# A fused eight-stage transformer kernel: first stage projected before its normalisation root, attention interior in another order

## The chip, the cores and the metric

The kernel runs on the 8 cores of one Trainium2 chip. Each core holds 2 of the 16 sequences (64 tokens each, 128 features), so 128 tokens, and runs the same program; no core talks to another. The metric is the device time of the slowest core in microseconds (us).

## The reference, cut to what matters

The input `x` and a context `ctx`, both (16, 64, 128), go through four blocks, with 16 heads of 8 features everywhere:

```
L0:  x += attn(ln(x), causal, rope) ;  x += cross(ln(x), ctx, rope) ;  x += gelu(ln(x) W1 + b1) W2 + b2
L1:  x += cross(ln(x), ln(ctx)) ;      x += silu(x W1 + b1) W2 + b2
L2:  the 10 best tokens of each sequence by a linear score are replaced with cross(x, ctx)
L3:  x += attn(ln(x)) ;  x += cross(ln(x), ln(ctx)) ;  x += mixture of 8 experts, top 2 (ln(x))
```

where an attention is `softmax(q k / sqrt(8)) v` with an output projection, and ln is a layer norm with gain and bias. The program names the six attentions sa0, ca0, ca1, ca2, sa3, ca3, the two MLPs ff0 and ff1, and the experts moe.

## The kernel before, in words

**Layout.** Activations lie features by tokens, 128x128 in f32, and every stage works on all 128 tokens at once; there is no loop over tiles. The five engines run instruction lists that were ordered by hand, one block for each engine, joined by counting semaphores. Each engine takes its list strictly in order. SP issues the weight DMAs (L281 to L298, x first, then the early table, sa0's weights, the late table, ca0's weights, and so on), and ScalarE issues three at its start (L400 to L402: sa0's query and key weights, the bias columns, ctx).

**A normalisation.** TensorE centres the features (a matmul with a centring matrix), ScalarE squares them (L418), TensorE sums a constant epsilon matmul (L834) and the squares (L839) into one PSUM tile, ScalarE takes Ln and then Exp with -0.5 (L412, L414), which is called the root. In sa0, VectorE multiplies gain and root in and adds the bias (`features`, L599, L601); only then are keys and queries projected (L1003, L1005, L842, L844), rotated by VectorE (`rope_biased`, L604 to L606), and keys spread over four slots by ScalarE (L475) and GpSimd (L348). In later stages the queries are projected from centred features and multiplied with the root after that (L702, L720, L754).

**An attention's interior** (`attention`, L950). TensorE writes the scores of four banks (two per sequence, `score`, L873) on top of a bias or a mask written before (`bias_scores`, L861; L1017). VectorE takes row maxima of each bank (L615) and subtracts them for banks 0, 2, 3 (L621); ScalarE does it for bank 1 in four pieces (L443). TensorE transposes each bank (L961), ScalarE takes the exponentials (L451), and between transposes TensorE does side work for later stages (`between`). Then for each sequence TensorE sums denominators and weighs values (L970, 16 instructions each). VectorE inverts the two denominators (L645, `normalize`), multiplies (heads_out, L653), and TensorE makes the output projection (L824, L826, L828), which `join_heads` issues after the bias matmul of the next stream (L817, `open_join`). ca2 also builds a mask of chosen tokens, and there the second sequence's denominator is already inverted on ScalarE by Ln and Exp (L523, L525). GpSimd prepares spread keys (L344), gains (L326), a rotated query bias (L360 to L362) and the stream with its bias (L335).

`keep_warm` (L803) issues dummy bf16 matmuls on zeros: 12 at the start, 2 and 8 in the first normalisation, 4, 2, 2 before the joins of ca1, sa3, ca3, and others that stay.

Of the kernel before, what the change touches and what calls it, by code (L numbers as in the profile page):

```python
# [1259 lines left out]
```

## Time and profile before

| | |
|---|---|
| median of 3 runs | 91.27 us (91.23 to 94.04) |
| the profiled execution | 90.39 us |
| its span on the slowest core (core 1) | 88.2 us |
| spans of the 8 cores | 87.5 to 88.2 us |
| busy, share of the span | TensorE 89%, weight loads 70%, VectorE 49%, ScalarE 54%, GpSimd 23% |

The span runs from the core's first to its last instruction; the execution's own time has 2.2 us more around it. Start times in rows are us from the span's start. TensorE's share counts pipelined matmuls, so it is not the share of its peak. Every f32 matmul shows as two instructions.

### The profile page before, as it was taken

Reading aid. Unit: us, or ns where it says so; the run is one execution under the profiler, and the core shown is the slowest. Engines: PE = TensorE matmul, PEld = TensorE weight load, DVE = VectorE, ACT = ScalarE, POOL = GpSimd, SP = SyncE. Lnnn points to the kernel's source line nnn. Section 1 sums busy time; section 2 is a strip of 40 time slices with the busy share of each in tenths; the row PEclk is TensorE's granted clock in tenths of the full one; section 3 lists DMA queues with packets and bytes.
Section 4 is the critical chain, followed back from the end, with each engine's and each line's share of the span. In section 5 each row is a group of like instructions: output and inputs, shape, how many; then the busy total and the mean of one; then the engine's idle time right before and its main releaser. Section 6 shows DMA issues by size and latency. Waiting matters only on the chain.

```text
span 88.2 us, 2485 instructions; the slowest of 8 cores (87.5 to 88.2 us)
## 1 busy us (share of the span) xinstructions
PE 78.4 (89%) x1006; PEld 62.0 (70%) x1006; DVE 43.2 (49%) x148; ACT 47.7 (54%) x145; POOL 19.9 (23%) x39
## 2 busy tenths in 40 slices
PE   6997799788999998989879797999899899999980
PEld 4557568565789983758648573777467699998980
DVE  2014697646673336561397549863765255211220
ACT  0540656431736961796757232913361888885750
POOL 3270635870007037007003920002000000000000
PEclk9999999999999999999999999999999999999999
DMA  0889999999997100000000000000000000000001
GB/s 21 142 237 306 310 261 296 286 313 364 312 357 305 59 7 0 0 7 0 0 0 0 7 0 0 0 7 0 0 0 7 0 0 0 0 0 7 0 0 33
DMA packets 2907, 8.04 MB, mean 91 GB/s; under 512 B 712, under 2 KB 1616, under 8 KB 2640
## 3 DMA queue, kind: packets, MB, share of 16 engines
q1 hardware_dynamic: 2464, 7.66, 28.2%
q10 hardware_dynamic: 432, 0.23, 0.9%
q8 instruction: 8, 0.13, 0.6%
q14 instruction: 3, 0.02, 0.1%
HBM read 7.82 MB, written 0.07 MB: 89 GB/s over the span
## 4 chain that ended last, share of the span: by engine, by line
PE 63%; DVE 17%; DMA 7%; ACT 3%; issue 3%; POOL 2%; SPq 1%; DVEq 0%
PE ps_s L1119 8%; PE ps_s L961 8%; DMA late_sb<-in_late 7%; PE ps_s L970 6%; DVE row_max L615 5%; PE ps_k L1129 4%; PE ps_q L1129 4%; PE ps_s L873 3%; PE ps_k L839 2%; PE ps_s L861 2%; PE ps_x L817 2%; PE ps_x L826 2%; DVE shifted L621 2%; DVE rden L645 2%; PE ps_q L842 2%
## 5 line engine op out<-in xcount | busy, mean ns | idle before, releaser
L552 ACT ACTIVATE hid_e<-ps_s,moe_cols_sb 128x128 f32<-128x128 f32 x32 | 11.4, 367 | 3.0 <-PE ps_s L1119 1.0
L1119 PE MATMUL ps_s<-feat,moe_sb 128*128 128x128 f32 x64 | 12.0, 277 | 0.3 <-DVE feat L601 0.3
L961 PE MATMUL ps_s<-ident,shifted 128*128 128x128 f32 x48 | 9.3, 292 | 2.3 <-DVE shifted L621 2.1
L443 ACT ACTIVATE shifted<-ps_s,row_max 128x64 f32<-128x64 f32 x24 | 5.6, 315 | 9.8 <-DVE row_max L615 9.8
L615 DVE TENSOR_REDUCE row_max<-ps_s 128x4 f32<-128x256 f32 x24 | 9.0, 416 | 3.2 <-PE ps_s L873 3.2
L451 ACT ACTIVATE probs_t<-ps_s 128x256 f32<-128x256 f32 x24 | 8.7, 386 | 3.0 <-PE ps_s L961 3.0
L1119 PEld LDWEIGHTS ps_s<-feat,moe_sb 128*128 128x128 f32 x64 | 9.5, 192 | 0.6 <-DVE feat L601 0.6
L405 ACT ACT_TABLE_LOAD x6 | 7.7, 1283 | 2.2 <-issue 2.1
L645 DVE RECIPROCAL rden<-ps_s 128x64 f32<-128x64 f32 x11 | 6.1, 558 | 4.5 <-PE ps_s L970 4.4
L961 PEld LDWEIGHTS ps_s<-ident,shifted 128*128 128x128 f32 x48 | 5.2, 144 | 4.3 <-DVE shifted L621 3.1
L873 PE MATMUL ps_s<-keys,queries 32*64 32x256 f32 x96 | 6.5, 384 | 1.3 <-DVE queries L606 0.5
L803 PE MATMUL ps_s<-zeros 128*32 128x256 bf16 x37 | 6.4, 328 | 0.9 <-POOL zeros L314 0.9
L621 DVE TENSOR_TENSOR shifted<-ps_s,row_max 128x256 f32<-128x256 f32 x18 | 6.9, 413 | 0.0
L418 ACT ACTIVATE squares<-ps_x 128x128 f32<-128x128 f32 x6 | 1.7, 278 | 9.1 <-PE ps_x L826 8.0
L1129 PE MATMUL ps_q<-moe_sb,hid_e 128*128 128x128 f32 x32 | 6.3, 278 | 0.0
L1129 PE MATMUL ps_k<-moe_sb,hid_e 128*128 128x128 f32 x32 | 5.9, 280 | 0.0
L873 PEld LDWEIGHTS ps_s<-keys,queries 32*64 32x64 f32 x96 | 3.4, 131 | 3.4 <-ACT keys L475 0.8
L335 POOL TENSOR_SCALAR stream_next<-stream,cols_sb 128x128 f32<-128x128 f32 x3 | 1.8, 606 | 16.7 <-DVE stream L577 16.7
L803 PEld LDWEIGHTS ps_s<-zeros 128*32 128x32 bf16 x37 | 3.7, 112 | 2.3 <-POOL zeros L314 0.9
L970 PE MATMUL ps_s<-probs_t,late_sb 128*32 128x64 f32 x192 | 5.2, 225 | 0.0
L970 PE MATMUL ps_s<-probs_t,values 128*32 128x64 f32 x192 | 4.9, 219 | 0.0
L1129 PEld LDWEIGHTS ps_q<-moe_sb,hid_e 128*128 128x128 f32 x32 | 4.9, 192 | 0.0
(214 smaller groups left out, 149.9 us busy)
## 6 DMA issues: line engine op xcount, KB each, us to landing
moe_sb<-in_moe_w SPq DMA_DIRECT2D x2, 2048.0 KB
w_sb<-in_weights SPq DMA_DIRECT2D x4, 320.0 KB, 10.0
mlp_sb<-in_mlp_w SPq DMA_DIRECT2D x2, 512.0 KB, 9.1
w2t_sb<-in_w2t SPq DMA_DIRECT2D x1, 256.0 KB, 6.2
w_sb<-in_weights SPq DMA_DIRECT2D x1, 256.0 KB, 8.6
w_sb<-in_weights SPq DMA_DIRECT2D x1, 192.0 KB, 5.1
late_sb<-in_late SPq DMA_DIRECT2D x1, 152.0 KB, 6.0
w_sb<-in_weights ACTq DMA_DIRECT2D x1, 128.0 KB, 3.0
```

What stands on the lines that cost most here:

```text
L405: nc.scalar.preload_act_table_set(name)
L451: nc.scalar.activation(probs_t[:, b], both, ACT.Exp, scale=SCALE).then_inc(probs_ready, 1)
L552: nc.scalar.activation(hid_e[:, e % 2, c, :], ps_s[:, c, 0:P], ACT.Gelu, bias=moe_cols_sb[:, i:i + 1]).then_inc(expert_active, 1)
L615: v.tensor_reduce(row_max[:, b], scores[b % STRIPS], AX_X, ALU.max, negate=(b == ACT_BANK)).then_inc(row_max_ready, 1)
L621: v.tensor_tensor(shifted[:, b].rearrange("p (t k) -> p t k", t=SLOTS), scores[b % STRIPS], most, ALU.subtract).then_inc(shift_done, 1)
L645: v.reciprocal(rden[:, s], ps_s[:, s * STRIPS, 0:SEQ]).then_inc(den_inverted, 1)
L803: mm(bank[0:BLOCK_F, WARM_N:2 * WARM_N], zeros16[:, :].broadcast_to([P, BLOCK_F]), zeros16[:, :].broadcast_to([P, WARM_N]), start=True, st ...
L873: ins = mm(ps_s[h * SEQ:(h + 1) * SEQ, s * STRIPS + g, 0:SLOTS * SEQ], queries[r, s], keys[r, a, s].rearrange("p t k -> p (t k)"), start=n ...
L961: ins = nc.tensor.transpose(ps_s[:, b, at:at + HALVES * SEQ], shifted[:, b, j * BLOCK:(j + 1) * BLOCK], ident[:, :])
L970: ins = mm(ps_s[k * BLOCK_F:(k + 1) * BLOCK_F, s * STRIPS + (what is not None), 0:SEQ], cells[:, h * HALF_F:h * HALF_F + BLOCK_F], probs_t ...
L1119: mm(ps_s[:, c, 0:P], moe1_sb[:, e, c * P:(c + 1) * P], feat[:, :], start=True, stop=True).then_inc(expert_hidden, 1)
L1129: ins = mm(ps_e[e % 2][:, 0:D], hid_e[:, e % 2, c, :], moe2_sb[:, e, c, :], start=(c == 0), stop=(c == CH - 1))
```

## The change

- **First stage.** Keys and queries of sa0 are projected from the centred features with the gain multiplied in (VectorE, one instruction), ahead of the root. The layer norm's bias goes through the weights in four one-column matmuls and is added to the projection biases. VectorE multiplies cosine and sine with the root (`rooted_angles`), then for keys and for queries one product of 256 columns and one reduction over three parts, the third of which is the rotated bias. GpSimd makes the rotated query bias, the features for the values (`feat_a`, `feat`), and both turned weights; its clearing of `values` is split in two, one half ahead of the turned weights. Causal table and bias columns change places between the early and late loads; the early table goes out on ScalarE's queue and the bias columns on SP's. ScalarE makes the bf16 mask.
- **Interior.** ScalarE shifts bank 0 instead of bank 1; the order of transposes is 1, 0, 2, 3; the row maxima of banks 2 and 3 are one reduction; side work stands right after the scores, after two transposes, and after the weighing. Denominators come first, in half groups as exponentials become ready, then the values. ScalarE inverts the second denominator in all attentions except sa0, and heads_out is made one sequence at a time.
- **Epsilon matmuls.** ca0's L834 is issued ahead of its query projection, ca1's ahead of ff0's output matmuls.
- **Query bias.** In ca1 and ca3 the bias matmuls of the second sequence stand between the scores of the first and of the second.
- Dummy matmuls: 8 at the start, none at the first square, 6 at the first root, 0, 1, 1 before the joins of ca1, sa3, ca3. Side work of ScalarE and GpSimd is moved accordingly (ca0's key sum goes to GpSimd and its folded query weights to ScalarE).

The diff, cut to its core:

```diff
-ACT_BANK = 1
+ACT_BANK = 0
+ORDER = (1, 0, 2, 3)
+DEN_BANK, O_BANK = (1, 2), (0, 3)
...
-WARM = {"start": 12, "first square": 2, "first root": 8}
-WARM_HEADS = {"sa0": 0, "ca0": 0, "ca1": 4, "ca2": 0, "sa3": 2, "ca3": 2}
+WARM = {"start": 8, "first root": 6}
+WARM_HEADS = {"sa0": 0, "ca0": 0, "ca1": 0, "ca2": 0, "sa3": 1, "ca3": 1}
...
+    zeros_first = values[:, 0:3].rearrange("p a b t f -> p (a b t f)")
+    zeros_last = values[:, 3:].rearrange("p a b t f -> p (a b t f)")
+    pool.memset(zeros_first, 0.0).then_inc(zeros_made, 1)
     pool.wait_ge(qk_loaded, 16)
-    pool.tensor_copy(as_halves(turned_weight("sa0", "q")), turned(weight("sa0", "q"))).then_inc(q_turned, 1)
-    pool.memset(values[:, :, :, :, :].rearrange("p a b t f -> p (a b t f)"), 0.0).then_inc(zeros_made, 1)
+    for which in "kq":
+        pool.tensor_copy(as_halves(turned_weight("sa0", which)), turned(weight("sa0", which))).then_inc(sa0_turned, 1)
+    pool.memset(zeros_last, 0.0).then_inc(zeros_made, 1)
+    pool.wait_ge(early_loaded, 16)
+    pool.wait_ge(first_biases, 1)
+    pool.wait_ge(cols_loaded, 16)
+    pool.tensor_scalar(roped_bias[:, 0], table("cos"), small("sa0", "bq"), None, ALU.mult)
+    link(pool.tensor_scalar(roped_bias[:, 1], table("sin"), small("sa0", "bqr"), None, ALU.mult))
+    pool.tensor_tensor(rope_q[:, 2], both(roped_bias[:, 0]), both(roped_bias[:, 1]), ALU.add).then_inc(query_bias_roped, 1)
...
-    pool.wait_ge(early_loaded, 16)
+    pool.wait_ge(first_copied, 1)
+    pool.wait_ge(root_ready, 1)
+    pool.tensor_tensor(feat_a[:, :], centred_sb[:, :], root[:, :], ALU.mult).then_inc(pool_feat_a, 1)
+    pool.wait_ge(pool_feat_a, 1)
+    pool.tensor_scalar(feat[:, :], feat_a[:, :], col("sa0", "b"), None, ALU.add).then_inc(feat_ready, 1)
     pool.wait_ge(keys_roped, 1)
-    pool.tensor_tensor(keys[:, 0, :, ACT_SLOTS:SLOTS, :], spread(rope_k[:, 2].rearrange("p s q -> p (s q)"), SLOTS - ACT_SLOTS), slots(ACT_SLOTS), ALU.mult).then_inc(keys_pool_spread, 1)
+    pool.tensor_tensor(keys[:, 0, :, ACT_SLOTS:SLOTS, :], spread(rope_k[:, 3].rearrange("p s q -> p (s q)"), SLOTS - ACT_SLOTS), slots(ACT_SLOTS), ALU.mult).then_inc(keys_pool_spread, 1)
...
-    sp.dma_start(early_sb[:, :], early).then_inc(early_loaded, 16)
+    sp.dma_start(cols_sb[:, :], cols).then_inc(cols_loaded, 16)
-    act.dma_start(cols_sb[:, :], cols).then_inc(cols_loaded, 16)
+    act.dma_start(early_sb[:, :], early).then_inc(early_loaded, 16)
...
+    def invert(name):
+        a = ATTNS.index(name)
+        act.wait_ge(den_ready, SEQS_CORE * (a + 1))
+        nc.scalar.activation(den_logs[:, :], ps_s[:, DEN_BANK[1], 0:SEQ], ACT.Ln).then_inc(den_logged, 1)
+        act.wait_ge(den_logged, a)
+        nc.scalar.activation(rden[:, 1], den_logs[:, :], ACT.Exp, scale=-1.0).then_inc(act_den_inverted, 1)
...
-    exponentials("ca1", range(BANKS))
+    exponentials("ca1", ORDER)
+    raw_keys("ca2")
+    invert("ca1")
     load_set("silu_and_others")
-    raw_keys("ca2")
...
+        def scores(b):
+            return ps_s[:, b, 0:SLOTS * SEQ].rearrange("p (t k) -> p t k", t=SLOTS)
+        def subtract_max(b):
+            dve.wait_ge(row_max_ready, (BANKS - 1) * a + min(b + 1, BANKS - 1))
+            most = row_max[:, b].rearrange("p (t k) -> p t k", k=1).broadcast_to([P, SLOTS, SEQ])
+            v.tensor_tensor(shifted[:, b].rearrange("p (t k) -> p t k", t=SLOTS), scores(b), most, ALU.subtract).then_inc(shift_done, 1)
+        for b in range(STRIPS):
+            dve.wait_ge(scores_ready, BANKS * a + b + 1)
+            v.tensor_reduce(row_max[:, b], scores(b), AX_X, ALU.max, negate=(b == ACT_BANK)).then_inc(row_max_ready, 1)
+        subtract_max(1)
+        if name == "ca2":
+            choose()
+        dve.wait_ge(scores_ready, BANKS * (a + 1))
+        both = ps_s[:, STRIPS:BANKS, 0:SLOTS * SEQ].rearrange("p b (t k) -> p b t k", t=SLOTS)
+        v.tensor_reduce(row_max[:, STRIPS:BANKS], both, AX_X, ALU.max).then_inc(row_max_ready, 1)
+        subtract_max(2)
+        subtract_max(3)
     def copy_folds(count, folds, smalls):
...
+        invert(0)
+        if name == "sa0":
+            invert(1)
+            copy_folds(1, (), (5, 3))
+            dve.wait_ge(den_inverted, inverted[0])
+            dve.wait_ge(o_ready, SEQS_CORE * (a + 1))
+            v.tensor_tensor(heads_out[:, :, :], ps_s[:, 0:BANKS:BANKS - 1, 0:SEQ], rden[:, :, :], ALU.mult).then_inc(o_normed, 1)
+            return
         dve.wait_ge(den_inverted, inverted[0])
+        if name == "ca2":
+            dve.wait_ge(chosen_used, 1)
+            v.tensor_tensor(rden_chosen[:, 0], rden[:, 0], ps_u[:, P:P + SEQ], ALU.mult).then_inc(den_chosen, 1)
+            dve.wait_ge(den_chosen, 1)
+        dve.wait_ge(o_ready, SEQS_CORE * a + 1)
+        v.tensor_tensor(heads_out[:, 0], ps_s[:, O_BANK[0], 0:SEQ], rden_chosen[:, 0] if name == "ca2" else rden[:, 0], ALU.mult)
         dve.wait_ge(o_ready, SEQS_CORE * (a + 1))
-        v.tensor_tensor(heads_out[:, :, :], ps_s[:, 1:BANKS:STRIPS, 0:SEQ], by[:, :, :], ALU.mult).then_inc(o_normed, 1)
+        if name == "ca2":
+            v.scalar_tensor_tensor(o_chosen[:, :], not_chosen[:, SEQ:P], 1.0, ps_s[:, O_BANK[1], 0:SEQ], ALU.subtract, ALU.mult).then_inc(o_chosen_made, 1)
+            dve.wait_ge(o_chosen_made, 1)
+            dve.wait_ge(act_den_inverted, a)
+            v.scalar_tensor_tensor(heads_out[:, 1], o_chosen[:, :], -1.0, rden[:, 1], ALU.mult, ALU.mult).then_inc(o_normed, 1)
...
+    def rope_first(n, ps, parts, dst):
+        v.tensor_tensor(parts[:, 0:2], ps.rearrange("p (t s q) -> p t s q", t=2, s=SEQS_CORE), rooted_angles[:, :, :, :], ALU.mult).then_inc(first_products, 1)
+        dve.wait_ge(first_products, n + 1)
+        return v.tensor_reduce(dst, parts[:, 0:3].rearrange("p t s q -> p (s q) t"), AX_X, ALU.add)
...
+    dve.wait_ge(squared, 1)
+    v.tensor_scalar(centred_sb[:, :], ps_centred, col("sa0", "g"), None, ALU.mult).then_inc(first_copied, 1)
+    dve.wait_ge(first_smalls, 2)
+    first = COLS.index(("sa0", "sbk"))
+    v.tensor_tensor(small_sb[:, 0:4], ps_u[:, 0:4], cols_sb[:, first:first + 4], ALU.add).then_inc(first_biases, 1)
     dve.wait_ge(early_loaded, 16)
+    dve.wait_ge(first_biases, 1)
+    link(v.tensor_scalar(rope_k[:, 0], angles("cos"), small("sa0", "bk"), None, ALU.mult))
+    v.scalar_tensor_tensor(rope_k[:, 2], angles("sin"), small("sa0", "bkr"), rope_k[:, 0], ALU.mult, ALU.add)
+    wait_root("sa0")
+    at, width = EARLY["cos"][0], 2 * SEQ
+    v.tensor_tensor(rooted_angles[:, :, :, :], early_sb[:, at:at + width].rearrange("p (t o q) -> p t o q", t=2, o=1).broadcast_to([P, 2, SEQS_CORE, SEQ]),
+                    root[:, :].rearrange("p (o s q) -> p o s q", o=1, s=SEQS_CORE).broadcast_to([P, 2, SEQS_CORE, SEQ]), ALU.mult).then_inc(angles_rooted, 1)
+    dve.wait_ge(angles_rooted, 1)
     dve.wait_ge(k_projected, 1)
-    rope_biased("sa0", "k", ps_k[:, P:3 * P], rope_k, rope_k[:, 2]).then_inc(keys_roped, 1)
+    rope_first(0, ps_s[:, 0, 0:2 * P], rope_k, rope_k[:, 3].rearrange("p s q -> p (s q)")).then_inc(keys_roped, 1)
     dve.wait_ge(q_projected, 1)
-    rope_biased("sa0", "q", ps_q, rope_q, queries[:, :, :]).then_inc(queries_ready, 1)
+    dve.wait_ge(query_bias_roped, 1)
+    rope_first(1, ps_q[:, 0:2 * P], rope_q, queries[:, :, :].rearrange("p s q -> p (s q)")).then_inc(queries_ready, 1)
     shift("sa0")
-    copy_folds(1, ((folded_sb[:, 0, :], fold_a), (as_halves(folded_sb[:, 1, :]), turned(fold_a))), (1, 3))
     dve.wait_ge(k_projected, 2)
     dve.wait_ge(keys_act_spread, 1)
     dve.wait_ge(keys_pool_spread, 1)
-    rope_biased("ca0", "k", ps_k[:, P:3 * P], rope_k, rope_k[:, 2]).then_inc(keys_roped, 1)
+    v.scalar_tensor_tensor(rope_k[:, 0], by_seq(ps_k[:, P:2 * P]), col("ca0", "bk"), angles("cos"), ALU.add, ALU.mult)
+    v.scalar_tensor_tensor(rope_k[:, 1], by_seq(ps_k[:, 2 * P:3 * P]), col("ca0", "bkr"), angles("sin"), ALU.add, ALU.mult).then_inc(keys_roped, 1)
...
+            if s == 1 and name in ("ca1", "ca3"):
+                bias_scores(name, (1,))
...
+        between(name, "scored")
+        for n, b in enumerate(ORDER):
+            if n == 2:
+                between(name, "half turned")
             if b == ACT_BANK:
                 pe.wait_ge(act_shift_done, a + 1)
             else:
-                pe.wait_ge(shift_done, (BANKS - 1) * a + b + (b < ACT_BANK))
+                pe.wait_ge(shift_done, (BANKS - 1) * a + b)
             for j in range(PAIRS):
                 at = SLOTS * SEQ + j * BLOCK
                 ins = nc.tensor.transpose(ps_s[:, b, at:at + HALVES * SEQ], shifted[:, b, j * BLOCK:(j + 1) * BLOCK], ident[:, :])
             ins.then_inc(scores_turned, 1)
+            if n == 2:
+                if name == "sa0":
+                    pe.wait_ge(late_loaded, 16)
+                pe.wait_ge(probs_ready, BANKS * a + 1)
+                weigh(name, None, 0, (2, 3))
+        pe.wait_ge(probs_ready, BANKS * a + 2)
+        weigh(name, None, 0, (0, 1)).then_inc(den_ready, 1)
+        pe.wait_ge(probs_ready, BANKS * a + 3)
+        weigh(name, None, 1, (0, 1))
+        pe.wait_ge(probs_ready, BANKS * a + 4)
+        weigh(name, None, 1, (2, 3)).then_inc(den_ready, 1)
         pe.wait_ge(values_ready, VALUED.index(name) + 1)
         for s in range(SEQS_CORE):
-            pe.wait_ge(probs_ready, BANKS * a + (s + 1) * STRIPS)
...
+            weigh(name, values, s, range(BLOCKS)).then_inc(o_ready, 1)
+        between(name, "last")
         if name == "ca3":
             pe.wait_ge(folds_copied, 1)
         else:
...
         if name == "ca0":
             pe.wait_ge(w_loaded["ff0"], 32)
-            pe.wait_ge(values_ready, VALUED.index("ca1") + 1)
+            pe.wait_ge(keys_raw_ready, 1)
             fold_hidden_bias((0, 1))
         keep_warm(WARM_HEADS[name], ps_q)
         join_heads(name)
...
+    open_variance()
     pe.wait_ge(centre_made, 1)
     pe.wait_ge(x_loaded, 16)
     mm(ps_centred, centre[:, :], x_first[:, :], start=True, stop=True).then_inc(centred_ready, 1)
-    keep_warm(WARM["first square"], ps_s[:, 3])
-    variance("sa0")
+    pe.wait_ge(cols_loaded, 16)
+    pe.wait_ge(qk_loaded, 16)
+    mm(ps_u[:, 0:1], weight("sa0", "k"), col("sa0", "b"), start=True, stop=True)
+    mm(ps_u[:, 2:3], weight("sa0", "q"), col("sa0", "b"), start=True, stop=True).then_inc(first_smalls, 1)
+    close_variance("sa0")
+    pe.wait_ge(sa0_turned, 2)
+    mm(ps_u[:, 1:2], turned_weight("sa0", "k"), col("sa0", "b"), start=True, stop=True)
+    mm(ps_u[:, 3:4], turned_weight("sa0", "q"), col("sa0", "b"), start=True, stop=True).then_inc(first_smalls, 1)
+    pe.wait_ge(first_copied, 1)
+    mm(ps_s[:, 0, 0:P], weight("sa0", "k"), centred_sb[:, :], start=True, stop=True)
+    mm(ps_s[:, 0, P:2 * P], turned_weight("sa0", "k"), centred_sb[:, :], start=True, stop=True).then_inc(k_projected, 1)
+    project_queries(weight("sa0", "q"), centred_sb[:, :], turned_weight("sa0", "q"))
     keep_warm(WARM["first root"], ps_s[:, 3])
-    pe.wait_ge(qk_loaded, 16)
-    pe.wait_ge(feat_ready, 1)
-    mm(ps_k[:, P:2 * P], weight("sa0", "k"), feat[:, :], start=True, stop=True)
-    pe.wait_ge(k_turned, 1)
-    mm(ps_k[:, 2 * P:3 * P], turned_weight("sa0", "k"), feat[:, :], start=True, stop=True).then_inc(k_projected, 1)
-    pe.wait_ge(q_turned, 1)
-    project_queries(weight("sa0", "q"), feat[:, :], turned_weight("sa0", "q"))
     pe.wait_ge(w_loaded["sa0"], 16)
     fold_output("sa0", fold_b)
     fold_bias("sa0", "bo", 0).then_inc(small0_made, 1)
     pe.wait_ge(ctx_loaded, 16)
+    pe.wait_ge(first_biases, 1)
     mm(ps_u[:, 0:P], centre[:, :], ctx_sb[:, :], start=True, stop=True)
+    pe.wait_ge(feat_ready, 1)
     project_values("sa0", feat, ps_u[:, P:2 * P])
     pe.wait_ge(mask_made, 1)
+    pe.wait_ge(first_products, 1)
...
+    pe.wait_ge(biases_ready, 2)
+    open_variance()
```

## Rows read from the trace of the kernel before

**Rows 1.** The chain of waits, in time: start us, us, what
```profile
2.09 6.02 DMA late_sb<-in_late
...
18.58 0.22 PE ps_k L834 x2
```
**Rows 2.** Timeline: first row maximum and output projection of each attention, in order
```profile
11.12 0.75 DVE L615 TENSOR_REDUCE row_max<-ps_s 128x4 f32<-128x256 f32 x2 [0.83 <-PE ps_s L873]
...
16.96 0.46 PE L824 MATMUL ps_u<-heads_out,w_sb 128*128 128x128 f32 x2 [0.46 <-DVE heads_out L653]
...
20.83 0.76 DVE L615 TENSOR_REDUCE row_max<-ps_s 128x4 f32<-128x256 f32 x2 [0.75 <-PE ps_s L873]
...
25.97 0.49 PE L826 MATMUL ps_x<-heads_out,woc_sb 128*128 128x128 f32 x2
...
34.10 0.76 DVE L615 TENSOR_REDUCE row_max<-ps_s 128x4 f32<-128x256 f32 x2 [0.75 <-PE ps_s L873]
...
39.25 0.49 PE L828 MATMUL ps_u<-heads_out,w_sb 128*128 128x128 f32 x2 [0.36 <-DVE heads_out L653]
...
44.80 0.76 DVE L615 TENSOR_REDUCE row_max<-ps_s 128x4 f32<-128x256 f32 x2
...
50.27 0.49 PE L826 MATMUL ps_x<-heads_out,woc_sb 128*128 128x128 f32 x2
...
54.15 0.75 DVE L615 TENSOR_REDUCE row_max<-ps_s 128x4 f32<-128x256 f32 x2
...
59.15 0.49 PE L826 MATMUL ps_x<-heads_out,woc_sb 128*128 128x128 f32 x2
...
62.37 0.75 DVE L615 TENSOR_REDUCE row_max<-ps_s 128x4 f32<-128x256 f32 x2 [0.83 <-PE ps_s L873]
...
67.18 0.49 PE L826 MATMUL ps_x<-heads_out,woc_sb 128*128 128x128 f32 x2
```
**Rows 3.** Timeline of the first stage
```profile
3.66 0.77 PE L997 MATMUL ps_x<-x_first,centre 128*128 128x128 f32 x2
...
4.53 0.28 ACT L418 ACTIVATE squares<-ps_x 128x128 f32<-128x128 f32 x1 [1.13 <-PE ps_x L997]
...
9.93 0.36 DVE L606 TENSOR_TENSOR queries<-rope_q 128x128 f32<-128x128 f32 x1
...
10.43 1.09 PE L873 MATMUL ps_s<-keys,queries 32*64 32x256 f32 x16 [0.52 <-DVE queries L606]
```
**Rows 4.** Timeline inside ca1's attention
```profile
34.89 0.93 ACT L443 ACTIVATE shifted<-ps_s,row_max 128x64 f32<-128x64 f32 x4 [1.93 <-DVE row_max L615]
...
36.62 0.66 PE L961 MATMUL ps_s<-ident,shifted 128*128 128x128 f32 x4
...
37.71 1.16 DVE L645 RECIPROCAL rden<-ps_s 128x64 f32<-128x64 f32 x2 [1.13 <-PE ps_s L970]
...
37.81 0.43 PE L970 MATMUL ps_s<-probs_t,late_sb 128*32 128x64 f32 x16
```
**Rows 5.** Timeline around ca2's second denominator and its stream
```profile
49.07 0.22 ACT L523 ACTIVATE den_logs<-ps_s 128x64 f32<-128x64 f32 x1 [0.55 <-PE ps_s L970]
...
49.26 0.45 POOL L392 TENSOR_TENSOR stream_next<-kept,chosen_bias 128x128 f32<-128x128 f32 x1
...
49.67 0.22 DVE L649 TENSOR_TENSOR rden_chosen<-rden,ps_u 128x64 f32<-128x64 f32 x1 [0.35 <-ACT rden L525]
```
**Rows 6.** Groups of instructions of VectorE: count, busy us, mean ns, idle before
```profile
L712 DVE COPY w2c_sb<-ps_q 128x512 f32<-128x512 f32 x1 | 0.7, 681 | 0.0
...
L606 DVE TENSOR_TENSOR rope_k<-rope_k 128x128 f32<-128x128 f32 x2 | 0.6, 292 | 0.1
```
**Rows 7.** Groups of instructions of GpSimd, same columns
```profile
L348 POOL TENSOR_TENSOR keys<-rope_k,early_sb 128x256 f32<-128x256 f32 x1 | 0.6, 612 | 3.5 <-DVE rope_k L606 3.5
...
L367 POOL TENSOR_TENSOR ctx_hat<-ctx_centred,ctx_root 128x128 f32<-128x128 f32 x1 | 0.5, 453 | 0.0
```
**Rows 8.** Stretches: length, busy of each engine, granted clock (PEclk), DMA share, GB/s
```profile
4.90:10.40 5.50, 4.42 (x39) 3.47 (x38) 2.66 (x10) 2.17 (x9) 1.99 (x3) 1.00 0.99 299
```

More of the change, by code:

```diff
@@ L89 @@
 EARLY, LATE, _at = {}, {}, 0
-for _n, _w in (("slot", SLOTS), ("cos", SEQ), ("sin", SEQ)):
+for _n, _w in (("slot", SLOTS), ("cos", SEQ), ("sin", SEQ), ("causal", SEQ)):
     EARLY[_n] = (_at, _w)
@@ L94 @@
 _at = 0
-for _n, _w in (("causal", SEQ), ("ones", 3 * HALF_F), ("fold", SEQ), ("before", SEQ), ("before8", EXPERTS * EXPERTS)):
+for _n, _w in (("ones", 3 * HALF_F), ("fold", SEQ), ("before", SEQ), ("before8", EXPERTS * EXPERTS)):
     LATE[_n] = (_at, _w)
@@ L460, in _ @@
             load_set("natural_log_exp_and_others")
-            act.wait_ge(sums_made, 1)
             square(1)
             take_root("sa0")
-            act.wait_ge(qk_loaded, 16)
-            nc.scalar.copy(as_halves(turned_weight("sa0", "k")), turned(weight("sa0", "k"))).then_inc(k_turned, 1)
             act.wait_ge(cols_loaded, 16)
             act.wait_ge(early_loaded, 16)
+            act.wait_ge(ident_made, 1)
+            nc.scalar.copy(ident16[:, :], ident[:, :])
+            nc.scalar.copy(causal16[:, :], table("causal")).then_inc(mask_made, 1)
+            act.wait_ge(keys_roped, 1)
+            for t in range(ACT_SLOTS):
+                ins = nc.scalar.activation(keys[:, 0, :, t, :], rope_k[:, 3], ACT.Copy, scale=table("slot")[:, t:t + 1])
+            ins.then_inc(keys_act_spread, 1)
             act.wait_ge(small0_made, 1)
@@ L491, in _ @@
             shift("ca0")
-            exponentials("ca0", range(BANKS))
+            place_values("ca1", ps_values)
+            exponentials("ca0", ORDER)
             raw_keys("ca1")
-            place_values("ca1", ps_values)
+            invert("ca0")
             square(3)
@@ L894, in between @@
             def between(name, at):
-                if name == "sa0" and at == 0:
+                if name == "sa0" and at == "scored":
                     pe.wait_ge(woc_act_copied, 1)
@@ L899, in between @@
                     fold_gain("ca0", "q", fold_a)
+                    pe.wait_ge(ctx_squared, 1)
+                    pe.wait_ge(ctx_centred_copied, 1)
+                    mm(ps_u[:, 2 * P:3 * P], mean_of[:, :], ctx_squares[:, :], start=True, stop=True).then_inc(ctx_variance_ready, 1)
                     fold_bias("ca0", "bq", 0)
-                if name == "sa0" and at == 1:
+                if name == "sa0" and at == "half turned":
+                    pe.wait_ge(w_loaded["ca0"], 16)
                     pe.wait_ge(ca0_turned, 2)
-                    fold_bias("ca0", "bqr", 1)
-                    pe.wait_ge(w_loaded["ca0"], 16)
-                    fold_bias("ca0", "bo", 2).then_inc(folds_made, 1)
@@ L933, in between @@
                     fold_bias("sa3", "bq", 0)
                     fold_bias("sa3", "bk", 1)
+                if name == "ca2" and at == "half turned":
+                    fold_bias("sa3", "bo", 2).then_inc(folds_made, 1)
                     pe.wait_ge(diag_made, 1)
                     mm(ps_u[:, P:2 * P], mean_of[:, :], chosen_diag[:, :], start=True, stop=True).then_inc(chosen_spread, 1)
[L937 to L938 removed]
@@ L948, in between, with weigh @@
                     fold_output("ca3", fold_b).then_inc(folds_made, 1)
+            def weigh(name, what, s, blocks):
+                bank = DEN_BANK[s] if what is None else O_BANK[s]
+                for h in range(HALVES):
+                    for k in blocks:
+                        cells = table("ones") if what is None else values[:, ATTNS.index(name), s * BLOCKS + k].rearrange("p t f -> p (t f)")
+                        ins = mm(ps_s[k * BLOCK_F:(k + 1) * BLOCK_F, bank, 0:SEQ], cells[:, h * HALF_F:h * HALF_F + BLOCK_F],
+                                 probs_t[:, s * STRIPS + k // PAIRS, k % PAIRS, h * SEQ:(h + 1) * SEQ], start=(h == 0), stop=(h == HALVES - 1))
+                return ins
@@ L1054, in _ @@
             ins.then_inc(stream_ready, 1)
-            variance("ca1")
+            close_variance("ca1")
             pe.wait_ge(gained_ready, 2)
```

182 lines of the change are left out of this document (74 added, 108 removed).

## The prediction

> **What bounds the kernel now.** I read the chain of waits first, then the timeline stage by stage, then the groups for durations of single forms. In the chain the reader sees one dependent sequence, with no engine that is full. Each attention runs scores, row maximum, subtraction, transpose, exponential, denominators, inversion, heads_out, projection; then square, variance, Ln, Exp, queries. So I measure stages as distances on that chain. I call R the start of the first row maximum of an attention and J the start of its output projection. From [rows 2], J minus R is 5.84 us in sa0, 5.14 in ca0, 5.15 in ca1, 5.47 in ca2, 5.00 in sa3 and 4.81 in ca3. The first stage has an own chain: it is the late load, issued at 2.09 and landed at 8.11 [rows 1], that releases VectorE for the mask copies and the rotations, and scores start at 10.43 [rows 3]. DMA is otherwise off the chain, and the experts behind 69.9 us are not touched.
>
> **First stage.** What is new is the path ahead of the scores. The late load leaves it, since the causal table comes with the early one. The squares end at 4.53 + 0.28 = 4.81 [rows 3], and the new work hangs on them.
> VectorE: the copy with gain 0.35 (4.87 to 5.2). It then waits for the four one-column matmuls; the last two stand behind the variance matmul on TensorE, which can start at 4.87 or, since 4 instructions at the slow pace of 3.66 (0.77 for two, [rows 3]) stand before it, at about 4.95; the smalls are then there at 5.6. Small add to 5.8; two rotated key biases, 0.29 each plus handover, to 6.45; rooted_angles, 256 columns, 0.41 by the row maximum's shape (0.75 for two with 0.34 between starts, [rows 2]), to 6.9; the keys' product 0.41 to 7.3; the reduction reads 384 elements, which I put between the 0.42 of 256 and the 0.68 of 512 elements in [rows 6], 0.55, so keys_roped at 7.9. The queries cost the same 0.96 again: 8.85.
> GpSimd: it starts its query bias when the small add is done, 5.86. Three instructions, two for the features and the spread keys stand in its list in this order: five at 0.45 to 0.61 each [rows 7], 2.3 to 3.1, so features at 8.15 to 8.9, I take 8.45; the spread keys follow, 0.61 [rows 7], to 9.1. This list, not VectorE's, comes last.
> TensorE: values from the features, 8.45 + 0.4, then four mask matmuls, 0.5, then the scores at 9.4. So scores start 1.0 us earlier than 10.43; the bounds of the GpSimd list give 9.1 and 10.0, gains of 1.3 and 0.4. The root (about 6.1) and the projections hide behind VectorE's key biases; the 6 dummies, sa0's output folding and ctx's centring stand in a hole of TensorE before 8.4, and cost nothing while the features come later than 7.6. ScalarE's shorter list (mask copies before the keys) has ended when keys are roped. The swapped DMAs weigh nothing: neither queue gets longer, and of both small loads neither is first used before 4.1.
>
> One rule speaks against moving work to GpSimd. In the trace VectorE's last query addition with two SBUF inputs takes 0.36 at 9.93 [rows 3], with GpSimd's reading beside it, where its twins take 0.29 [rows 6]: a touch costs 0.07. The Trainium skill (SBUF — State Buffer, section Who interferes with whom) says that a VectorE instruction with two SBUF inputs and a GpSimd instruction that reads SBUF exclude each other, and the later one waits for the whole of the other. By that rule two VectorE instructions (a key bias, rooted_angles) would add up to 0.6 to the list of GpSimd and the scores would start at 10.0; by the row they add 0.15.
>
> **Interior, from R.** Maxima of banks 0 and 1 as before. The first subtraction (bank 1) now waits for the maximum of bank 1 to be complete, 0.1 more than before: it runs R+0.80 to 1.2. The joint maximum of two banks takes 0.68 by the 512-element copy [rows 6], R+1.13 to 1.81; the subtractions end at R+2.26 and R+2.59. In ca1 before, the last ended at R+2.42 (36.52), so VectorE is 0.17 late here. But in ca1 the last two transposes started at 36.62 and 36.84 (R+2.52, R+2.74) behind side work, and now start at R+2.32 and R+2.66, as side work stands earlier. From the last transpose to the second sequence's denominators it was 37.81 - 36.84 = 0.97 [rows 4], so these start at R+3.63, instead of 3.71.
> What really changes is the end. Before, VectorE's two inversions were in a row, 1.16 from 37.71 to 38.87 [rows 4], R+4.77, then heads_out. Now the first inversion starts about R+3.45 and is over when the second denominator comes. This one (half a group, 0.4 until seen) is given to ScalarE at R+4.05; Ln, Exp and the handover take 49.67 - 49.07 = 0.60 [rows 5], then half of heads_out 0.22 [rows 5], handover 0.06: J at R+4.9. The first half of heads_out and both weighings (start R+3.75 and 3.95) hide in that. ScalarE's shift takes 0.93 [rows 4] but starts 0.33 earlier, for bank 0.
> Per attention: ca0 5.14 to 4.9, -0.24. ca1 5.15 to 4.9, but ScalarE must still load the silu table and place values behind the inversion, and is free at about R+6.4 where the first hidden tile is due at R+6.3, so -0.1. ca2: GpSimd's stream_next, ended at 49.71, R+4.91 [rows 5], is not earlier, as it hangs on the same small sums; then TensorE needs the bias matmul before the join, J at R+5.27: -0.2. sa3 5.00 to 4.9, -0.1. ca3 had no side work to remove, 4.81 to 4.9, +0.1. sa0: here both inversions stay on VectorE, but the transposes lose the side work of ca0 (three groups) and VectorE the folds ahead of the inversions; the denominators come at R+3.63, the second inversion ends at R+4.65, the small sum and heads_out at 5.15; TensorE's rest (two bias folds that wait for ScalarE's copies at R+4.1, ca0's values 0.4, the bias matmul) ends at R+5.1: J at R+5.3, -0.55. Sum: -1.1.
> New waits: before T2, ca0 has TensorE wait for ScalarE's placed values (R+1.95), with the keys and both last transposes queued behind it; these are due at R+2.3, so it is covered by 0.1 only.
>
> **Epsilon matmuls.** Two instructions, 0.22 [rows 1], lie between the squares and the variance in ca0 and ca1. Moved, they stand in gaps: ca0's in the wait for the stream, ca1's ahead of the wait for the first hidden tile. -0.22 twice, -0.44. In ca0 the rotated queries are ready 0.13 before the new root, so the whole 0.22 survives. Bounds: 0 and -0.44.
>
> **Query bias.** In ca3 the scores were held back by bias matmuls for 0.08; in ca1 not at all. Second-sequence scores come 0.53 later, seen at R+1.06, just ahead of R+1.13. -0.08, with bounds -0.1 and +0.2.
>
> **Dummies.** Nothing on the chain: those of the start ended at 3.6, when x had only just landed, and the joins' ones lay in waits.
>
> **Sum.** -1.0 - 1.1 - 0.44 - 0.08 = -2.6 us, from the profiled execution's 90.39 (span 88.2 and 2.2 around it) to 87.8. The median of the runs is 0.9 above the profiled one, and I carry that: 91.27 - 2.6 = 88.65, say 88.7. A measurement of this kernel can tell about 2% (1.8 us) from no change.
>
> **Rivals.**
> Interior order pays nothing. Joint maximum and extra waits eat what the earlier denominators give: ca0 and ca1 stay, ca3 and sa3 lose 0.1 to 0.2, sa0 gets 0.35. For it: ca3, the one attention without side work, has the shortest interior already. Against: the second inversion visibly ends last in four of six. -1.0 - 0.44 - 0.15 gives 89.7.
> GpSimd's list is long. At the upper bound with the exclusion of above, scores start at 10.0 to 10.1 and the first stage gives 0.4; the rest stays: 89.3.
> More is gained: GpSimd at the low bound, interiors end at R+4.7, 87.5.
> Slower: TensorE's clock. The change removes 12 dummies and opens holes before the features. The granted clock is 1.00 from 4.9 on [rows 8], the level of 2.4 GHz, after dummies without a pause; before that two matmul instructions took 0.77 [rows 3] against 0.49 [rows 2]. If it stays at or falls to the low level in the first stage and sa0's interior, each of some 12 short groups on the chain (variance, projections, values, masks, scores, transposes, weighings, joins) pays 0.28, 3.4 in all; that is 0.8 more than the change gives, and it decides from nine such groups on: 92.0. Against it: TensorE is busy 4.42 of 5.50 us there [rows 8], and the epsilon and small matmuls fill the place of the dummies in part.
> That the change doesn't do what it says I rule out: the moves are plain in the lists of the engines.
>
> **Numbers.** Forecast (88.0 to 89.2) 0.50; interior pays nothing 0.16; GpSimd's list 0.14; more gained 0.13; slower 0.07. Range 87.2 to 90.6: it leaves out the slower case and what lies past the best one. Faster by over 2% means below 89.45: forecast, more gained, most of GpSimd's case and a little of the interior's, 0.75. Within 2%: 0.19. Slower: 0.06.
>
> **What would show it.** Right: scores of sa0 at 9.4 with GpSimd's spread keys or the masks as releaser; J minus R near 4.9 in ca0, sa3, ca3 and 5.3 in sa0, heads_out released by ScalarE's Exp; no epsilon matmul between square and variance in ca0 and ca1; last subtraction at R+2.6. Wrong: matmuls of the first stage at 0.77 past 5 us; a longer joint maximum than 0.7; GpSimd's features past 9; denominators waiting for an exponential that placed values held up.

## The result: slower, and the profile after

The changed kernel took 95.81 us (median of 4 runs, 95.02 to 96.85) against 91.38 (4 runs) for the kernel before: the ratio is 1.046, with a 95% interval of 1.038 to 1.055; it leaves out the slowest execution of each kernel (94.04 and 96.85), which lay over 1.5% above its fastest. I had forecast 88.7 and a range to 90.6; the sign was wrong. The profiled execution has a span of 93.5 us on its slowest core, core 2, against 88.2.

Two things are seen at once in the spans. This is the list of cores of the changed kernel; before, the eight lay between 87.5 and 88.2.

```profile
core 0: 92.4 us, clock 1.000
core 1: 93.1 us, clock 1.000
core 2: 93.5 us, clock 1.000
core 3: 90.6 us, clock 1.000
core 4: 91.8 us, clock 1.000
core 5: 91.1 us, clock 1.000
core 6: 91.3 us, clock 1.000
core 7: 91.2 us, clock 1.000
```

The cores spread by 3 us, though all run the same instructions, and even the best one is above the old ones. So there is a part that varies by core and a part that does not. I measure both with the distances of the prediction: R is the start of an attention's first row maximum, J the start of its output projection. The eight cores of each of these two runs agree within 0.02 us on J minus R outside sa0, so one core's rows stand for all. In the experiments below ca0 is an exception, of which the last section tells.

| | S, sa0's scores | J-R sa0 | ca0 | ca1 | ca2 | sa3 | ca3 |
|---|---|---|---|---|---|---|---|
| before (core 1) | 10.43 | 5.84 | 5.14 | 5.15 | 5.47 | 5.00 | 4.81 |
| after (core 2) | 13.02 | 6.17 | 5.43 | 5.40 | 6.07 | 5.37 | 5.38 |
| forecast | 9.4 | 5.3 | 4.9 | 4.9 | 5.3 | 4.9 | 4.9 |

From these two cores: S +2.6, S to the first R +0.5, the six interiors +2.4 (2.2 with the 5.99 that sa0 takes on cores at full pace), and J to the next R -0.44, together +5.0, which is the distance of the first expert matmul (69.94 to 74.98). Behind it the instructions kept their distances up to the final store; the span ends another 0.3 later, behind that store.

**The varying part** is TensorE's pace in the first stage. These are lines of core 2's timeline; the first number is the start, the second how long the line's instructions were busy.

```profile
0.88 1.89 PE L872 MATMUL ps_s<-zeros 128*32 128x256 bf16 x8 [0.88 <-POOL zeros L325]
...
2.69 0.80 PE L901 MATMUL ps_k<-eps_col,mean_of 128*128 128x128 f32 x2
...
3.92 0.77 PE L1092 MATMUL ps_x<-x_first,centre 128*128 128x128 f32 x2 [0.43 <-DMA x_first<-in_x]
...
5.12 0.55 PEld L909 LDWEIGHTS ps_k<-squares,mean_of 128*128 128x128 f32 x2
...
7.50 0.68 POOL L342 TENSOR_SCALAR roped_bias<-early_sb,small_sb 128x64 f32<-128x64 f32 x1
7.51 0.45 DVE L749 TENSOR_TENSOR rooted_angles<-early_sb,root 128x256 f32<-128x256 f32 x1
...
9.85 0.80 PE L961 MATMUL ps_x<-centre,w_sb 128*128 128x128 f32 x2
...
12.06 1.03 PE L1118 MATMUL ps_s<-causal,ident 128*128 128x256 bf16 x4
13.02 0.30 PEld L951 LDWEIGHTS ps_s<-keys,queries 32*64 32x64 f32 x8 [0.41 <-issue]
13.02 1.98 PE L951 MATMUL ps_s<-keys,queries 32*64 32x256 f32 x16
```

A pair of f32 matmuls takes 0.77 to 0.80 us here, as the one at 3.66 did before [rows 3], and not 0.49 [rows 2]; a pair of weight loads takes 0.55, where it takes 0.30 later; the 16 score instructions take 1.98 and not 1.09 [rows 3]. The eight dummies at the start take 1.89 us and begin 0.21 us apart; the eight of the fast core shown under e1 take 1.06 and begin 0.11 apart. That is a factor of two, the ratio of the clock's two levels, 1.2 and 2.4 GHz.

The column of the granted clock shows 1.00 in all these stretches, as it did before [rows 8], but that does not mean the upper level. The clock records that the trace holds for this core begin only at 15.39 us, with 1.00, and a stretch ahead of the first record is given as 1.00 because nothing is recorded there. On every core of the changed kernel the first record lies, to within 0.1 us, between its last slow and its first fast f32 weight load. So the first record tells when the pace rises: at 4.4 to 6.9 us on the five cores of the kernel before that have one (the other three have none, and their first fast weight loads are at 5.2 to 5.4), and at 8.7 to 15.4 us on the eight of the changed one. Scores follow it: they start at 10.70 on core 3, where the record is at 8.67, and at 12.26 and 13.02 on cores 1 and 2, where it is at 15.33 and 15.39. TensorE waited little: it was simply slow, and the queue behind it came late.

**The fixed part** is inside the attentions. The timeline of ca3's (R = 66.84):

```profile
66.84 0.76 DVE L652 TENSOR_REDUCE row_max<-ps_s 128x4 f32<-128x256 f32 x2 [0.75 <-PE ps_s L951]
...
67.97 0.68 DVE L658 TENSOR_REDUCE row_max<-ps_s 128x8 f32<-128x512 f32 x1
...
69.16 0.44 PE L1051 MATMUL ps_s<-ident,shifted 128*128 128x128 f32 x2 [0.40 <-DVE shifted L648]
...
69.53 0.42 PE L1034 MATMUL ps_s<-probs_t,late_sb 128*32 128x64 f32 x8
69.64 0.38 ACT L480 ACTIVATE probs_t<-ps_s 128x256 f32<-128x256 f32 x1 [0.40 <-PE ps_s L1051]
...
69.88 0.44 PE L1051 MATMUL ps_s<-ident,shifted 128*128 128x128 f32 x2
...
70.71 0.56 DVE L679 RECIPROCAL rden<-ps_s 128x64 f32<-128x64 f32 x1 [1.08 <-PE ps_s L1034]
...
71.25 0.22 ACT L486 ACTIVATE den_logs<-ps_s 128x64 f32<-128x64 f32 x1 [0.52 <-PE ps_s L1034]
71.51 0.26 ACT L488 ACTIVATE rden<-den_logs 128x64 f32<-128x64 f32 x1
...
71.87 0.23 DVE L706 TENSOR_TENSOR heads_out<-ps_s,rden 128x64 f32<-128x64 f32 x1
...
72.22 0.49 PE L895 MATMUL ps_x<-heads_out,woc_sb 128*128 128x128 f32 x2
```

VectorE is where I put it: the joint maximum at R+1.13 for 0.68. The third transpose stands at R+2.32, as forecast. But the half group of denominators that follows starts 0.37 later, and the last transpose 0.35 after that, at R+3.04 and not at R+2.66. The eight weighing instructions take 0.35 from their start until TensorE turns to the transpose; a whole group of 16 was followed by another such group after 0.2 to 0.25. Everything up to J moves with it.

### The profile page after: what moved, and what is told of

Its sections match the earlier page's. It is cut to its first block, busy times and chain, and to the rows that moved or that the text cites. A ratio compares the mean times of both kernels' runs of the same rounds, so it can differ in the third digit from the quotient of the medians.

```text
span 93.5 us, 2487 instructions; the slowest of 8 cores (90.6 to 93.5 us)
## 1 busy us (share of the span) xinstructions
PE 85.6 (92%) x1000; PEld 68.0 (73%) x1000; DVE 42.9 (46%) x139; ACT 51.1 (55%) x156; POOL 23.2 (25%) x47
## 4 chain that ended last, share of the span: by engine, by line
PE 69%; DVE 18%; ACT 4%; DMA 3%; issue 3%; DVEq 0%
PE ps_s L1034 9%; PE ps_s L1223 8%; PE ps_s L1051 6%; PE ps_s L951 4%; DVE shifted L648 4%; PE ps_k L1233 4%; DVE row_max L652 4%; PE ps_q L1233 4%; DMA x_first<-in_x 3%; PE ps_k L909 3%; DVE row_max L658 3%; PE ps_x L886 2%; PE ps_x L895 2%; ACT root L443 2%; ACT logs L441 2%
## 5 line engine op out<-in xcount | busy, mean ns | idle before, releaser
L588 ACT ACTIVATE hid_e<-ps_s,moe_cols_sb 128x128 f32<-128x128 f32 x32 | 11.4, 367 | 3.0 <-PE ps_s L1223 1.0
L951 PE MATMUL ps_s<-keys,queries 32*64 32x256 f32 x96 | 7.8, 429 | 1.2 <-ACT queries L565 0.4
L1034 PE MATMUL ps_s<-probs_t,late_sb 128*32 128x64 f32 x192 | 8.3, 224 | 0.0
L1034 PEld LDWEIGHTS ps_s<-probs_t,late_sb 128*32 128x32 f32 x192 | 5.9, 109 | 2.4 <-ACT probs_t L480 1.3
L652 DVE TENSOR_REDUCE row_max<-ps_s 128x4 f32<-128x256 f32 x12 | 4.5, 419 | 6.5 <-PE ps_s L951 6.4
L679 DVE RECIPROCAL rden<-ps_s 128x64 f32<-128x64 f32 x7 | 3.9, 558 | 6.0 <-PE ps_s L1034 6.0
L872 PE MATMUL ps_s<-zeros 128*32 128x256 bf16 x29 | 5.4, 343 | 0.9 <-POOL zeros L325 0.9
## 6 DMA issues: line engine op xcount, KB each, us to landing
w_sb<-in_weights SPq DMA_DIRECT2D x1, 256.0 KB, 10.4
```

The costliest lines, as they stand in the source:

```text
L588: nc.scalar.activation(hid_e[:, e % 2, c, :], ps_s[:, c, 0:P], ACT.Gelu, bias=moe_cols_sb[:, i:i + 1]).then_inc(expert_active, 1)
L652: v.tensor_reduce(row_max[:, b], scores(b), AX_X, ALU.max, negate=(b == ACT_BANK)).then_inc(row_max_ready, 1)
L872: mm(bank[0:BLOCK_F, WARM_N:2 * WARM_N], zeros16[:, :].broadcast_to([P, BLOCK_F]), zeros16[:, :].broadcast_to([P, WARM_N]), start=True, st ...
L951: ins = mm(ps_s[h * SEQ:(h + 1) * SEQ, s * STRIPS + g, 0:SLOTS * SEQ], queries[r, s], keys[r, a, s].rearrange("p t k -> p (t k)"), start=n ...
L1034: ins = mm(ps_s[k * BLOCK_F:(k + 1) * BLOCK_F, bank, 0:SEQ], cells[:, h * HALF_F:h * HALF_F + BLOCK_F], probs_t[:, s * STRIPS + k // PAIRS ...
```

## The experiments

All four were made to tell these parts apart. They ran beside the kernel before, which took 91.15 us there (median of 7); their ratios are to that.

**e1: the dummies back, all else as changed.**

```diff
-WARM = {"start": 8, "first root": 6}
+WARM = {"start": 12, "first square": 2, "first root": 8}
...
 mm(ps_centred, centre[:, :], x_first[:, :], start=True, stop=True).then_inc(centred_ready, 1)
+keep_warm(WARM["first square"], ps_s[:, 3])
```

> The changed kernel with 12 dummies at the start, 2 behind the centring matmul and 8 at the first root, as before. Theory A (the removed dummies keep TensorE at its slow pace, 0.55 us for two f32 weight loads instead of 0.30, until 8 to 15.6 us): fast pairs begin before 8 us on every core, sa0's scores start at 9.2 to 9.8 us, and the run comes to 92.5 to 93.5 us, as the interiors stay 2.2 us longer than before. Rival B (the one-column and epsilon matmuls that stand at the start now are what keeps it slow): the pace stays slow past 9 us and the time stays at 95 to 96.

Measured: 97.4 us, ratio 1.068 (1.064 to 1.072), slower than the changed kernel itself (1.046). On five cores fast weight loads begin at 3.6 to 5.0 us; on the other three the first clock record is at 12.5, 16.8 and 17.0, with spans of 93.6, 95.1 and 95.0 where the five have 89.9 to 91.7 (they pause in ca0 besides, for 0.2 to 1.5 us, of which the last section tells). In the other three executions of the same program it was not the same cores that took 94 us or more: core 3, for one, took 90.0 in the second and 95.0 in the first. The metric is the slowest core, so the dummies made most cores quick and the result worse. Neither theory stands: A's dummies don't suffice, B's "slow on every core past 9 us" is false. What the run does show is the first stage at full pace. Core 4:

```profile
5.65 0.47 PE L1103 MATMUL ps_s<-centred_sb,w_sb 128*128 128x128 f32 x2
...
6.72 1.06 PE L872 MATMUL ps_s<-zeros 128*32 128x256 bf16 x8
7.71 0.49 PE L961 MATMUL ps_x<-centre,w_sb 128*128 128x128 f32 x2
...
9.08 0.45 PE L927 MATMUL ps_u<-w_sb,feat 128*64 128x64 f32 x8 [0.43 <-POOL feat L374]
9.46 0.61 PE L1119 MATMUL ps_s<-causal,ident 128*128 128x256 bf16 x4
10.00 1.09 PE L951 MATMUL ps_s<-keys,queries 32*64 32x256 f32 x16
```

The values wait for GpSimd's features, then masks, then scores at 10.0: the path of the forecast, at its late bound.

**e2: the kernel before with the fewer dummies.**

```diff
-WARM = {"start": 12, "first square": 2, "first root": 8}
+WARM = {"start": 8, "first square": 0, "first root": 6}
```

> The kernel before with 8, 0 and 6 dummies in place of 12, 2 and 8. Theory A: the fast pace begins 2 to 8 us later, sa0's scores start at 11 to 13 us instead of 10.4, and the time is 92.5 to 95. Rival B: unchanged, 91.3, fast pairs from 4.7 to 7.6 us as before.

Measured: 91.98 us, ratio 1.007 (1.003 to 1.011). The first clock records move from 4.4-6.9 us to 6.7-10.5, so the dummies do bear on the rise; scores start at 10.1 to 11.4 us instead of 9.7 to 10.4. It costs 0.6 us and not 1 to 4, and two of the eight cores have a pause in ca0 besides (last section). So the removed dummies are a part of the cause, and the smaller one. With the same 8 and 6 dummies the changed kernel's records come at 8.7 to 15.4, later again; and where the record is near 10 us, its scores start at 11.3 to 11.4 (profiled run above), some 1.9 later than at an early rise (9.38, e3), the old kernel's at 11.1 to 11.4, at most 1.6 later than before. So the new first stage gets the full pace later and loses a little more by it; how much belongs to each is not split further.

**e3: whole groups of denominators.**

```diff
-if n == 2:
-    if name == "sa0":
-        pe.wait_ge(late_loaded, 16)
-    pe.wait_ge(probs_ready, BANKS * a + 1)
-    weigh(name, None, 0, (2, 3))
...
+if name == "sa0":
+    pe.wait_ge(late_loaded, 16)
 pe.wait_ge(probs_ready, BANKS * a + 2)
-weigh(name, None, 0, (0, 1)).then_inc(den_ready, 1)
-pe.wait_ge(probs_ready, BANKS * a + 3)
-weigh(name, None, 1, (0, 1))
+weigh(name, None, 0, range(BLOCKS)).then_inc(den_ready, 1)
 pe.wait_ge(probs_ready, BANKS * a + 4)
-weigh(name, None, 1, (2, 3)).then_inc(den_ready, 1)
+weigh(name, None, 1, range(BLOCKS)).then_inc(den_ready, 1)
```

> The changed kernel with each sequence's denominators summed in one group of 16 instructions behind the last transpose. Theory C (a group of weighings between two transposes costs a gap of 0.17 us on either side, and delays the last transpose by 0.38 us): the last transpose of ca3 starts at R+2.66 instead of R+3.04, J - R in ca0, ca1, sa3, ca3 falls by 0.3 to 0.45 from 5.43, 5.40, 5.37, 5.38. Rival D (the length comes from the joint maximum or from ScalarE's inversion): it falls by under 0.15.

Measured, in one run: 94.8 us. J minus R is 5.62 in sa0, 5.06, 5.05, 6.08, 5.00 and 5.01 in the others (ca0's on the four cores that have no pause there, of which below): 0.37 less in sa0, ca0, sa3, ca3, 0.35 less in ca1, nothing in ca2. In ca3 the last transpose starts at R+2.66. Theory C holds with its size; D is out. In this run two cores have their first clock record at 4.0 and 4.1 us with the 8 and 6 dummies, started scores at 9.40 and 9.38, and had spans of 87.4. There the first stage gave what was forecast, 9.4. The other six cores have the record at 9.3 to 15.9. Core 3's GpSimd list, at the full pace, shows why 9.4 is met:

```profile
5.49 0.54 POOL L341 TENSOR_SCALAR roped_bias<-early_sb,small_sb 128x64 f32<-128x64 f32 x1 [0.69 <-issue]
6.01 0.73 POOL L342 TENSOR_SCALAR roped_bias<-early_sb,small_sb 128x64 f32<-128x64 f32 x1
...
7.79 0.62 POOL L374 TENSOR_SCALAR feat<-feat_a,cols_sb 128x128 f32<-128x128 f32 x1
8.37 0.61 POOL L377 TENSOR_TENSOR keys<-rope_k,early_sb 128x256 f32<-128x256 f32 x1
```

**e4: two maxima for banks 2 and 3.**

```diff
-dve.wait_ge(scores_ready, BANKS * (a + 1))
...
-v.tensor_reduce(row_max[:, STRIPS:BANKS], both, AX_X, ALU.max).then_inc(row_max_ready, 1)
+for b in range(STRIPS, BANKS):
+    dve.wait_ge(scores_ready, BANKS * a + b + 1)
+    v.tensor_reduce(row_max[:, b], scores(b), AX_X, ALU.max).then_inc(row_max_ready, 1)
```

> The changed kernel with the maxima of banks 2 and 3 taken in two instructions again. Theory C: VectorE was late by 0.17 us because of it at most, but with the half group in between the last transpose waits for that, so J - R changes by under 0.1 us in ca0, ca1, sa3, ca3. Rival D: it falls by 0.2 us or more.

The waits of the subtractions and of ScalarE's shift count one maximum more. Measured, in one run: 96.16 us; J minus R 5.37 to 5.38, 5.34, 5.31, 5.31 in ca0 (on the five cores where no pause lengthens it), ca1, sa3, ca3, so 0.06 to 0.07 less in each. Joining the maxima costs a little and gains nothing. The time itself says nothing of the edit: the first clock records lie between 4.3 and 15.2 us by core, and the slowest core (94.3) is one that paused in ca0, whose J minus R is 8.30 there.

## Why the prediction was wrong, step by step

**What bounds the kernel, and the untouched tail**: right; the experts kept their length up to the final store.

**First stage, -1.0.** The path was right and its time too (9.4, met at 9.38 and 9.40 on two cores of e3; 10.0 on a fast core of e1, where GpSimd's list starts at 6.17 instead of 5.49), but only where TensorE gets the full pace early. The step that failed is TensorE's pace: I had put the first 5 us at the slow pace and all after it at the full one, and on the slowest core it stayed slow until 15.39. The rival "Slower: TensorE's clock" had the mechanism and a chance of 0.07, at a price of 3.4; the stretch from the start to the first R costs 3.1 more than before and 4.1 more than forecast. Two of my sums are slightly off: the slow clock decides from ten groups on, not nine (9 x 0.28 = 2.5), and the exclusion's two instructions are 0.7 (0.29 and 0.41), not 0.6. I held it unlikely since the new epsilon and small matmuls would stand in for the dummies. They don't: TensorE was called busy without a pause from 4 to 14 us (2.00 of 2.00 us in each stretch of the list below, of core 2) and the pace did not rise. The 1.00 behind it is the empty column of above, and I had read the 1.00 of [rows 8] as a granted clock too; on that core the first record is at 4.85, so there it held.

```profile
4.00:6.00 2.00, 2.00 (x10) 2.00 (x11) 0.35 (x1) 0.28 (x1) 1.52 (x3) 1.00 0.61 113
6.00:8.00 2.00, 2.00 (x10) 2.00 (x11) 1.18 (x5) 0.92 (x4) 1.02 (x2) 1.00 0.93 236
8.00:10.00 2.00, 2.00 (x10) 1.11 (x9) 1.93 (x4) 0.69 (x2) 1.82 (x5) 1.00 1.08 231
10.00:12.00 2.00, 2.00 (x14) 1.71 (x14) 0.00 (x0) 0.42 (x2) 2.00 (x5) 1.00 0.99 154
12.00:14.00 2.00, 2.00 (x20) 1.05 (x20) 0.00 (x0) 0.95 (x4) 0.06 (x1) 1.00 0.91 338
```

The columns are length, busy of TensorE, its weight loads, VectorE, ScalarE and GpSimd, granted clock, DMA share, GB/s. The Trainium skill (TensorE: Matmul & The Clock Gate, Part 1) says that the low level is the default and that activity releases it; the slow pace from the start agrees, but this stretch, busy by the profile, was not released. The dummies favour an early rise, and neither ensure it nor are needed for it: with all of them the new first stage had it before 5 us on five of eight cores (e1), with 8 and 6 on three of 24 (the changed kernel, e3, e4). What in the new first stage keeps three of eight cores of e1 slow (the one-column matmuls, the weight loads in pairs, the holes) was not tried and stays open.

**Interior, -1.1.** Measured +2.2, in three parts.

The half group: I counted its instructions as filling a wait of TensorE. It delays the last transpose by 0.38, and J by 0.35 to 0.37 in five attentions, 1.8 in all. This is shown by e3.

The inversion: I let the second inversion on ScalarE save its turn behind the first. The rows of before said otherwise: the first inversion started at 37.71 and lasted 0.57, to 38.28, just when the second denominator (37.81 + 0.49) came [rows 4], so there was no queue to save. ScalarE's pair takes 0.62 from its start to VectorE's (71.25 to 71.87), VectorE's instruction 0.56. From the second denominators to J it was 39.25 - 37.81 = 1.44 before. In e3, where the second group is whole again, it is R+3.57 to R+5.01 in ca3, 1.44 too; in the changed kernel, counted from the second half of that group, 1.40. I had written 1.27. That this edit is worth nothing is read from these rows; putting it back alone was not run.

ca2: forecast -0.2, measured +0.6, and e3 leaves it at 6.08. These are core 2 of the changed kernel, then core 3 of e3, then core 1 of the kernel before:

```profile
53.27 1.04 POOL L367 TENSOR_TENSOR keys<-keys_raw,early_sb 128x512 f32<-128x512 f32 x1
...
53.74 0.64 DVE L703 SCALAR_TENSOR_TENSOR heads_out<-o_chosen,rden 128x64 f32<-128x64 f32 x1
54.44 0.30 PEld L895 LDWEIGHTS ps_x<-heads_out,woc_sb 128*128 128x128 f32 x2 [0.72 <-DVE heads_out L703]
...
47.88 1.04 POOL L367 TENSOR_TENSOR keys<-keys_raw,early_sb 128x512 f32<-128x512 f32 x1
48.00 0.99 DVE L703 SCALAR_TENSOR_TENSOR heads_out<-o_chosen,rden 128x64 f32<-128x64 f32 x1
...
49.67 1.04 POOL L344 TENSOR_TENSOR keys<-keys_raw,early_sb 128x512 f32<-128x512 f32 x1
...
49.93 0.29 DVE L653 TENSOR_TENSOR heads_out<-ps_s,rden_chosen 128x128 f32<-128x128 f32 x1
```

The second half of heads_out, now with both inputs in SBUF, takes 0.64 where such a half takes 0.22, and ends 0.07 behind GpSimd's spreading of keys (54.31). In e3 it starts 0.35 earlier against that spreading, takes 0.99, and ends 0.07 behind it again. So it is on all eight cores of the changed kernel and of e1, e3 and e4: 0.64 to 0.66, or 0.99 to 1.01 in e3, and always an end 0.07 to 0.09 behind the keys. In the old kernel heads_out read PSUM and took 0.29 in the midst of the same instruction. The rule of the Trainium skill (SBUF — State Buffer, section Who interferes with whom), that such a pair excludes each other for the whole instruction, agrees with these rows. I had priced it, at a touch of 0.07 or by the rule, for the first stage alone, and not in ca2 at all. This is 0.42 of ca2's 0.6, and why e3 gained nothing there. In the first stage the cost was small: GpSimd's second bias instruction is 0.68 to 0.73 long beside rooted_angles, where its first is 0.54 to 0.55.

With whole groups the interiors sum to 0.4 above those before: ca2 is 0.6 and ca3 0.2 more (its last subtraction ends at R+2.60 instead of R+2.41), sa0 0.2 and ca0 and ca1 0.1 each less, sa3 as before. My sum of -1.1 had no half group, no exclusion, and a queue of inversions that did not exist.

**Epsilon matmuls, -0.44, and query bias, -0.08**: J to the next R fell by 0.30 in ca0, by 0.16 in the stretch to ca1 and by 0.08 to ca3, and rose by 0.08 to ca2. The sum is -0.46, where -0.52 was forecast; these parts were not run alone.

**Dummies, nothing**: wrong, 0.6 us by e2 when removed from the first stage of the kernel before. **DMA, nothing**: nothing on the chain ahead of the scores speaks against it.

The range failed on the interior and on the pace alike: by this count either alone (3.3 and 4.1 us off) would have brought the time to or above that of the kernel before.

## What to carry to other kernels

Find out at which pace each TensorE row of a short kernel's start runs, from its weight loads, before moving work there, and judge a change of that part on all cores, as the slowest one is the metric. Count each change between tile shapes on TensorE as a gap of its own, here about 0.35 us for eight short instructions between transposes. Before taking an instruction off a queue, check in the rows that the queue is what it waits for, and that the replacement doesn't read two SBUF tensors beside a long GpSimd instruction.

## What was not expected of the hardware

The slow pace at the start is not in the granted-clock column, which gives 1.00 where the trace has no record yet, and with the same program it ended at 3.5 us on one core and at 17.0 on another of the same chip (e1).

On some cores TensorE stood still in ca0. Core 4 of e3:

```profile
21.93 0.49 PE L961 MATMUL ps_x<-centre,w_sb 128*128 128x128 f32 x2
24.02 0.69 PE L927 MATMUL ps_k<-w_sb,ctx_feat 128*64 128x64 f32 x8 [1.60 <-issue]
24.64 1.12 PE L1051 MATMUL ps_s<-ident,shifted 128*128 128x128 f32 x4
```

and the same core's list of stretches, columns as above:

```profile
24.00:26.00 2.00, 1.98 (x15) 1.86 (x15) 0.20 (x1) 1.11 (x4) 0.00 (x0) 0.50 1.15 360
```

All that the program waits for there was long done (ctx's features at 19.93, ca1's weights landed at 13.99), yet TensorE waited 1.60 us, and then had a granted clock of 0.50, the 1.2 GHz level, in this stretch; ca0's J minus R was 7.84. In e2, the old program, core 2 paused 0.52 us in the middle of the same eight value matmuls. In e1 the pause stands elsewhere, among ca0's scores. Core 1, and a line of its list of DMA queues (packets, MB, share of the 16 engines):

```profile
20.01 1.07 PE L951 MATMUL ps_s<-keys,queries 32*64 32x256 f32 x11
...
22.02 0.65 PE L951 MATMUL ps_s<-keys,queries 32*64 32x256 f32 x5 [0.94 <-issue]
...
q8 instruction: 8, 0.13, 0.7%
```

The place is the same in another count: in the changed kernel, e1, e3 and e4 it is always behind the 213th weight load of TensorE that the trace has, and e1 has eight dummies more ahead of it. That points to the instruction list itself. The queue called instruction moves eight packets of 16 KB, and the trace has their times: on core 4 of e3 the first landed at 22.60 and TensorE went on at 24.02, on core 1 of e1 at 20.52 and 22.02. In all 16 pauses of this kind (one core of the changed kernel, seven of e1, four each of e3 and e4, 0.14 to 1.7 us long) TensorE goes on 1.36 to 1.57 us behind that landing; in the two of e2, 1.2 and 1.3. So TensorE most likely waited for its own instructions, which load while the weights do (360 GB/s in the stretch above); no run moved or removed that load, so it is not shown. It can decide which core is the slowest: in e4 it does. In the profiled run of the changed kernel only core 1 paused, for 0.2 us, and its ca0 was no longer for that.
